# Summing the state products in pairs by a DMA from GpSimd ahead of their transposes, with five ring parts

## The chip, the cores and the metric

The kernel runs on one core of one Trainium2 chip. The metric is the device time of one execution in microseconds; a change of time is a ratio of medians. The core's engines are named here as the profile names them: PE (TensorE; PEld are its weight loads), DVE (VectorE), ACT (ScalarE), POOL (GpSimd) and SP (SyncE, which in this kernel only issues DMAs). Each engine works through its own program in order and waits on semaphores that the others raise.

## The reference

Four layers follow one another on `x` of shape (4 batches, 256 positions, 256 features), each added to `x`. The first is a selective state-space scan, the one that the change touches:

```python
xc  = causal_conv(in_proj_w @ ctx)                  # 256 channels e, 256 positions l
u   = silu(xc + conv_b)
dt_lo, Bm, Cm = split(x_proj_w @ u, [8, 16, 16])
delta = softplus(dt_proj_w @ dt_lo + dt_proj_b)
def step(state, xs):                                # state: 256 channels x 16 states n
    dA = exp(d_t[..., None] * A)
    state = state * dA + (d_t * u_t)[..., None] * B_t[:, None, :]
    y_t = einsum('ben,bn->be', state, C_t)          # a sum over the 16 states
y = (ys + D * u) * silu(z)
x = x + swapaxes(y)
# then, each added to x:
#   a mixture of 8 experts (a router takes the top 2), a projection and an RMS norm
#   attention weights from ctx applied to layernorm(x)
#   alpha-weighted low-rank maps (U, V) of layernorm(x)
```

All of it is float32.

## The kernel before, in words

**Tiling.** A batch `b` (0 to 3) has its 256 channels in two halves `h` of 128 partitions, and 256 positions in the free dimension. The scan layer is done for a batch at a time. The other three layers are done for a unit `j` at a time (0 to 7), which is half of a batch's positions on 128 partitions; units 2b and 2b+1 can start when batch b's scan layer has been added to `x` (`x1`, L469).

**The scan of one batch** runs over the 16 states n, each on tiles of 128x512 (two halves by 256 positions):
- ACT computes `dA = exp(delta * A_n)` into PSUM bank n % 2 (L615), POOL computes `dBu = du * B_n` (L460), DVE runs the recurrence along the free dimension in place in the PSUM bank (L806).
- DVE multiplies the states by `C_n` into `hC[n % 2]` (L819, called g below).
- PE transposes the four 128x128 blocks of `hC` into the PSUM bank `yT`, accumulating over the states (L997, called gT below), so that the sum over n is made in PSUM. The skip term D*u opens that accumulation (`skip`).
- When gT of all states is in, DVE multiplies by the gate (`y`, L826) and POOL adds `x` (L469).

`dBu`, `hC` and `dA` have two buffers each: POOL's `dBu` of state n waits for the recurrence of state n-2, ACT's `dA` of state n for g of n-2, DVE's g of state n for gT of n-2.

**B and C rows.** They are the same for all channels, so each is broadcast to 128 partitions by a DMA from HBM. A ring `Brep`, `Crep` of six parts holds them, each part 4 states (512 KB for B and 512 KB for C). Part p may be loaded when the states of part p-6 have been used. SP issues these loads, and behind them in the same program the load of the late weights (`late_sb`) and the stores of the results.

**The order.** Nothing is scheduled at run time. A table `WHEN` gives for each of the five engines the number at which each piece of each batch or unit stands in its program, and `run` emits the pieces in that order. So scan pieces of batch b+1 stand among the unit pieces of batch b on every engine. The pieces named below are, on PE: `expert` c (one of four chunks of seven matmuls of 512 columns, two experts each), `combT`, `proj`, `xn1T`, `xn2T`, `xn3T`, `h1`, `lg2`; on DVE: `eg` (product of an expert chunk, L746), `scan`, `g`; on POOL: small normalisation pieces (L427, L430), `esum` (sums of expert chunks, L503 and L506), `gates`, `xn1b`, `ynw`.

Of the kernel before, what the change touches and what calls it, by code (L numbers as in the profile page):

```python
# [45 lines left out]
RING = 6  # L46
# [17 lines left out]
        "x": ((0,),), "BC_rows": ((1, 6, 13, 17),),  # L64
        "BC": ((2, 8, 14, 19), (4, 9, 15, 20), (5, 11, 16, 21), (7, 12, 18, 22)), "late": ((3,),),
        "eb_rows": ((10,),), "store": ((23, 24, 25, 26, 27, 28, 29, 30),),
    },
    "pool": {
        "g_rstd": ((0, 1, 19, 27),), "du": ((2, 16, 45, 76),),
        "dBu": ((3, 21, 50, 81), (4, 22, 51, 83), (5, 23, 52, 87), (6, 26, 56, 89), (7, 28, 59, 90), (8, 29, 60, 94),  # L70
# [4 lines left out]
        "esum": ((38, 57, 75, 92, 109, 122, 132, 140), (40, 58, 78, 95, 111, 124, 133, 141)),  # L75
        "ynw": ((46, 64, 88, 105, 119, 129, 135, 144),), "yrms": ((47, 65, 91, 106, 118, 131, 137, 145),),
        "a_rstd": ((54, 73, 98, 110, 125, 134, 139, 146),), "b_rstd": ((61, 85, 108, 117, 130, 138, 143, 147),),
    },
    "act": {
        "uth": ((0, 12, 37, 81),), "dtBC": ((1, 15, 43, 86),), "sp_abs": ((2, 17, 46, 91),),  # L80
        "sp_pos": ((3, 19, 48, 89),), "sp_exp": ((4, 23, 49, 98),), "zn": ((5, 9, 40, 79),),
        "sp_log": ((6, 27, 66, 102),), "zth": ((7, 20, 50, 97),),
# [86 lines left out]
def build(nc, early, late, experts, expert_b, dt_projT, ctxT, x, out):  # L169
    with ExitStack() as stack:  # L170
# [987 lines left out]
```

## Time and profile before

| | us |
|---|---|
| median of 3 runs (258.36 to 261.4) | 260.0 |
| the profiled execution, device time | 260.5 |
| its span in the trace | 258.7 |
| outside the span (260.5 - 258.7) | 1.8 |

| engine | busy us | share of the span |
|---|---|---|
| PE | 223.5 | 86% |
| DVE | 203.4 | 79% |
| ACT | 186.5 | 72% |
| POOL | 168.7 | 65% |

The profile's page gives for each engine its busy time, and the same in 40 equal slices of 6.5 us. DMA-issuing instructions are not counted as busy. The view of windows gives busy time for chosen stretches. The recurrence (L806) runs from 26.4 to 191.8 us; that stretch is called the scan stage here, and what follows the tail.

### The profile page before, as it was taken

The page shows a single profiled execution, that of the slowest core. Times are in us where ns is not written, and L with a number is a line of the kernel's source. Part 1 is how long each engine was busy: PE and PEld are TensorE (multiplying, and loading weights), DVE is VectorE, ACT ScalarE, POOL GpSimd, SP SyncE. Part 2 cuts the span into 40 slices and gives each one's busy share as a digit, 9 for nine tenths or more (in the row PEclk, how much of TensorE's full clock was granted, in tenths as well). Part 3 has the DMA queues.
Part 4 walks back from the last instruction along what each step waited for, and adds up shares of the span by engine and source line. Part 5 has one row for each costly group of instructions (what it writes and reads, how often), then busy time and mean ns, then how long its engine had stood idle before and what let it go on. Part 6 is the DMA issues. An engine that isn't in the chain of part 4 may idle for free. (4 is left out here: it accounts for less than half of the span.)

```text
span 258.7 us, 4024 instructions
## 1 busy us (share of the span) xinstructions
PE 223.5 (86%) x1132; PEld 170.6 (66%) x1132; DVE 203.4 (79%) x396; ACT 186.5 (72%) x438; POOL 168.7 (65%) x236
## 2 busy tenths in 40 slices
PE   8682967649679898999999989999999999989884
PEld 5451744438457676858767876887877869777562
DVE  2188879999999999999999999999996354445422
ACT  2239367875689999999999799599569485674340
POOL 3016825578598898899789799888767554380400
PEclk9955577777988999999999999999999999999999
DMA  7939819472049000049720000000000000000001
GB/s 258 403 124 367 340 38 291 168 206 121 0 111 345 39 1 3 1 104 340 312 64 0 21 3 1 0 4 20 1 0 23 0 0 24 0 3 20 23 0 41
DMA packets 7526, 24.70 MB, mean 95 GB/s; under 512 B 1224, under 2 KB 2896, under 8 KB 7120
## 3 DMA queue, kind: packets, MB, share of 16 engines
q1 hardware_dynamic: 7504, 24.44, 26.9%
q8 instruction: 9, 0.15, 0.2%
q14 instruction: 13, 0.11, 0.1%
HBM read 23.24 MB, written 1.18 MB: 94 GB/s over the span
## 5 line engine op out<-in xcount | busy, mean ns | idle before, releaser
L460 POOL TENSOR_TENSOR dBu<-du,Brep 128x512 f32<-128x512 f32 x64 | 82.4, 1296 | 19.1 <-DVE dA L806 18.9
L806 DVE TENSOR_TENSOR_SCAN dA<-dA,dBu 128x512 f32<-128x512 f32 x64 | 77.2, 1217 | 0.7 <-POOL dBu L460 0.2
L615 ACT ACTIVATE dA<-delta,negA_n 128x256 f32<-128x256 f32 x128 | 55.0, 466 | 10.6 <-DVE hC L819 10.2
L997 PE MATMUL yT<-early_sb,hC 128*128 128x128 f32 x256 | 40.7, 292 | 6.7 <-DVE hC L819 6.4
L819 DVE TENSOR_TENSOR hC<-dA,Crep 128x512 f32<-128x512 f32 x64 | 42.8, 678 | 3.2 <-PE yT L997 2.6
L997 PEld LDWEIGHTS yT<-early_sb,hC 128*128 128x128 f32 x256 | 31.0, 149 | 16.1 <-DVE hC L819 11.8
L629 ACT ACTIVATE ew_raw<-ew_raw,whalf 128x256 f32<-128x256 f32 x64 | 35.0, 594 | 4.5 <-POOL whalf L496 3.5
L746 DVE TENSOR_TENSOR ew_raw<-hE,ew_raw 128x512 f32<-128x512 f32 x32 | 21.6, 679 | 11.0 <-ACT ew_raw L629 10.9
L916 PE MATMUL hE<-ew_hi,xh 128*128 128x512 f32 x64 | 28.8, 450 | 1.0 <-DVE ew_raw L746 0.7
L916 PE MATMUL hE<-ew_lo,xh 128*128 128x512 f32 x64 | 25.5, 398 | 0.0
L916 PE MATMUL hE<-ew_hi,xl 128*128 128x512 f32 x64 | 25.4, 398 | 0.0
L916 PE MATMUL pP<-ctx,early_sb 128*128 128x256 f32 x64 | 18.9, 459 | 4.5 <-DVE gate L778 3.9
L916 PEld LDWEIGHTS pP<-ctx,early_sb 128*128 128x128 f32 x64 | 14.7, 236 | 8.6 <-DVE gate L778 4.3
L624 ACT ACTIVATE ew_raw<-hE 128x512 f32<-128x512 f32 x32 | 18.7, 583 | 1.3 <-PE hE L916 1.2
L916 PEld LDWEIGHTS hE<-ew_hi,xh 128*128 128x128 f32 x64 | 12.3, 193 | 6.1 <-DVE ew_raw L746 3.8
L916 PEld LDWEIGHTS hE<-ew_lo,xh 128*128 128x128 f32 x64 | 12.2, 191 | 2.9
L427 POOL TENSOR_TENSOR grstd<-gmv,neg_half 128x2 f32<-128x2 f32 x4 | 3.2, 811 | 16.1 <-DVE gmv L755 14.4
L916 PEld LDWEIGHTS hE<-ew_hi,xl 128*128 128x128 f32 x64 | 12.4, 194 | 2.0 <-issue 0.2
L916 PE MATMUL hE<-eb_rows,ones2r 128*128 128x512 f32 x32 | 12.5, 391 | 0.0
L506 POOL TENSOR_TENSOR ew_raw<-ew_raw 128x512 f32<-128x512 f32 x8 | 10.2, 1273 | 2.9 <-DVE ew_raw L746 2.8
L427 POOL TENSOR_TENSOR brstd<-bmv,neg_half 128x1 f32<-128x1 f32 x8 | 4.6, 579 | 11.0 <-DVE bmv L742 10.9
L503 POOL TENSOR_TENSOR ew_raw<-ew_raw 128x512 f32<-128x512 f32 x8 | 10.3, 1287 | 2.2 <-DVE ew_raw L746 2.1
(179 smaller groups left out, 471.5 us busy)
## 6 DMA issues: line engine op xcount, KB each, us to landing
Brep<-BC_rows SPq DMA_DIRECT2D x16, 512.0 KB, 7.1
Crep<-BC_rows SPq DMA_DIRECT2D x16, 512.0 KB, 8.0
ew_raw<-experts SPq DMA_DIRECT2D x1, 2048.0 KB, 9.7
late_sb<-late SPq DMA_DIRECT2D x1, 1950.0 KB, 9.9
xin<-x SPq DMA_DIRECT2D x1, 1024.0 KB, 11.7
out<-xout SPq DMA_DIRECT2D x8, 128.0 KB, 1.9
early_sb<-early SPq DMA_DIRECT2D x1, 763.0 KB, 4.5
ctx<-ctxT SPq DMA_DIRECT2D x1, 512.0 KB, 6.0
```

The costliest lines, as they stand in the source:

```text
L427: nc.gpsimd.tensor_tensor(dst, src, neg_half[:, 0:src.shape[-1]], ALU.pow).then_inc(done.sem, 1)
L460: nc.gpsimd.tensor_tensor(dBu[:, n % 2], du[:, b % 2], rows(Brep, b, n).unsqueeze(1).to_broadcast([P, H, L]), ALU.mult).then_inc(dBu_done. ...
L503: nc.gpsimd.tensor_tensor(esum, eg[:, 0], eg[:, 1], ALU.add).then_inc(esum_done.sem, 1)
L506: nc.gpsimd.tensor_tensor(esum, esum, eg[:, c], ALU.add).then_inc(esum_done.sem, 1)
L615: i = fn(halves(dA[n % 2][:, :])[:, h], delta[:, b % 2, h], ACT.Exp, scale=negA_n[:, h * DS + n:h * DS + n + 1])
L624: fn(eth[:, c], hE[(c + 1) % 2][:, :], ACT.Tanh, scale=0.5).then_inc(eth_done.sem, 1)
L629: i = fn(eth[:, c, k * D:(k + 1) * D], eth[:, c, k * D:(k + 1) * D], ACT.Identity, scale=w, bias=w)
L746: v.tensor_tensor(eg[:, c], hE[(c + 1) % 2][:, :], eth[:, c], ALU.mult).then_inc(eg_done.sem, 1)
L806: v.tensor_tensor_scan(out=dA[n % 2][:, :], data0=dA[n % 2][:, :], data1=dBu[:, n % 2].rearrange("p h l -> p (h l)"), initial=0.0, op0=ALU ...
L819: v.tensor_tensor(hC[:, n % 2], halves(dA[n % 2][:, :]), rows(Crep, b, n).unsqueeze(1).to_broadcast([P, H, L]), ALU.mult).then_inc(g_done. ...
L916: return nc.tensor.matmul(out_, lhsT, rhs, start=first, stop=last, **kw)
L997: i = nc.tensor.matmul(halves(yT[:, :])[:, k, h * P:(h + 1) * P], hC[:, n % 2, h, k * P:(k + 1) * P], ident, is_transpose=True, start=Fals ...
```

## The change

- DVE writes the product g of an even state into one of three buffers `pairs`, and that of the odd state behind it into one of two buffers `odd`.
- POOL then issues a DMA that adds `odd` into `pairs` in SBUF (256 KB, accumulate on write). It waits for the odd product ahead of it. There are 8 such adds per batch, 32 in all.
- PE waits for the add to land and transposes only the sum: 8 gT per batch in place of 16.
- An even product waits for gT of the sum three pairs back, an odd product for the add of two pairs back.
- The two new buffer sets take 5 x 4 KB per partition in place of 2 x 4 KB; the ring of B and C goes from six parts to five.
- The table `WHEN` is new for every engine.

```diff
-RING = 6
+RING = 5
+PAIRS = DS // 2
+SUMS = 3
...
     "pool": {
...
+        "add": ((8, 35, 71, 120), (11, 40, 80, 122), (14, 43, 87, 131), (17, 48, 90, 133), (20, 55, 92, 139), (25,
+            57, 101, 144), (30, 66, 108, 150), (29, 65, 107, 149)), "x1": ((34, 70, 115, 155),),
...
-        hC = sb("hC", [P, 2, H, L])
-        warm = hC[:, 0, 0]
+        pairs = sb("pairs", [P, SUMS, H, L])
+        odd = sb("odd", [P, 2, H, L])
+        warm = pairs[:, 0, 0]
...
+                for n in range(PAIRS):
+                    if (b := at("add", n)) is None:
+                        continue
+                    k = b * PAIRS + n
+                    wait(pool, g_done, b, 2 * n + 2)
+                    nc.gpsimd.dma_start(pairs[:, k % SUMS], odd[:, k % 2], accum_op=ALU.add).then_inc(odd_added[k % 2].sem, 16)
...
-                    if n >= 2:
-                        wait(dve, gT_done, b, n - 1)
+                    k = b * PAIRS + n // 2
+                    if n % 2:
+                        wait(dve, odd_added[k % 2], k // 2 - 1)
+                        product = odd[:, k % 2]
                     else:
-                        wait(dve, gT_done, b - 1, DS - 1 + n)
-                    v.tensor_tensor(hC[:, n % 2], halves(dA[n % 2][:, :]),
+                        if k >= SUMS:
+                            wait(dve, gT_done, (k - SUMS) // PAIRS, (k - SUMS) % PAIRS + 1)
+                        product = pairs[:, k % SUMS]
+                    v.tensor_tensor(product, halves(dA[n % 2][:, :]),
                                     rows(Crep, b, n).unsqueeze(1).to_broadcast([P, H, L]), ALU.mult).then_inc(g_done.sem, 1)
...
-                for n in range(DS):
+                for n in range(PAIRS):
                     if (b := at("gT", n)) is None:
                         continue
-                    wait(pe, g_done, b, n + 1)
+                    q = b * PAIRS + n
+                    wait(pe, odd_added[q % 2], q // 2)
                     for k in range(H):
                         for h in range(H):
-                            i = nc.tensor.matmul(halves(yT[:, :])[:, k, h * P:(h + 1) * P], hC[:, n % 2, h, k * P:(k + 1) * P], ident,
-                                                 is_transpose=True, start=False, stop=n == DS - 1 and k == h == H - 1, skip_group_check=True)
+                            i = nc.tensor.matmul(halves(yT[:, :])[:, k, h * P:(h + 1) * P], pairs[:, q % SUMS, h, k * P:(k + 1) * P], ident,
+                                                 is_transpose=True, start=False, stop=n == PAIRS - 1 and k == h == H - 1, skip_group_check=True)
```

The first two places are POOL's program. In batch 3, from the `dBu` of state 10 on, before:

```order
L460 TENSOR_TENSOR dBu<-du,Brep 128x512
L510 TENSOR_TENSOR ynw<-xn1b,late_sb 128x256
L427 TENSOR_TENSOR yrms<-yss,neg_half 128x1
L460 TENSOR_TENSOR dBu<-du,Brep 128x512
L427 TENSOR_TENSOR brstd<-bmv,neg_half 128x1
L430 TENSOR_SCALAR bshift<-bmv,brstd 128x1
L503 TENSOR_TENSOR ew_raw<-ew_raw 128x512
```

and of the change, around the `dBu` of states 9 to 12 of the same batch:

```order
L473 DMA pairs<-odd 128x512
L465 TENSOR_TENSOR dBu<-du,Brep 128x512
L473 DMA pairs<-odd 128x512
L465 TENSOR_TENSOR dBu<-du,Brep 128x512 x2
L493 TENSOR_TENSOR xn1b<-xn,late_sb 128x256
L514 TENSOR_TENSOR ew_raw<-ew_raw 128x512
L465 TENSOR_TENSOR dBu<-du,Brep 128x512
L473 DMA pairs<-odd 128x512
```

The adds now stand between the `dBu` that DVE's next recurrences need; everything behind an add waits for its product and for its issue.

At the end of the last batch, POOL's rows from `ynw` of unit 4 to `x1` of batch 3, before:

```order
L510 TENSOR_TENSOR ynw<-xn1b,late_sb 128x256
L487 TENSOR_SCALAR w<-gth 128x1
L488 TENSOR_SCALAR w<-gth 128x1
L492 TENSOR_SCALAR pick<-late_sb,topf,w 128x8
L493 TENSOR_SCALAR pick<-late_sb,topf,w 128x8
L496 TENSOR_TENSOR whalf<-pick 128x8
L469 TENSOR_TENSOR x<-y,xin 128x512
```

and of the change:

```order
L521 TENSOR_TENSOR ynw<-xn1b,late_sb 128x256
L473 DMA pairs<-odd 128x512 x2
L432 TENSOR_TENSOR yrms<-yss,neg_half 128x1
L514 TENSOR_TENSOR ew_raw<-ew_raw 128x512
L493 TENSOR_TENSOR xn1b<-xn,late_sb 128x256
L517 TENSOR_TENSOR ew_raw<-ew_raw 128x512
L480 TENSOR_TENSOR x<-y,xin 128x512
```

The last two adds are issued one behind the other, that of pair 7 first (the table has 149 for it and 150 for pair 6), so both wait for the product of state 15; it is so in every batch.

PE's program at the end of the last batch (hC or pairs into yT are gT, seven rows into hE are one `expert` chunk, ew_raw into pA or pP is `combT`), before:

```order
L997 MATMUL yT<-early_sb,hC 128x128 x8
L1004 MATMUL pA<-early_sb,x 128x128 x2
L1004 MATMUL pB<-early_sb,xn 128x128 x2
L916 MATMUL hE<-ew_hi,xh 128x512
```

and of the change:

```order
L931 MATMUL hE<-eb_rows,ones2r 128x512
L1013 MATMUL yT<-early_sb,pairs 128x128 x8
L1020 MATMUL pB<-early_sb,xn 128x128 x2
L1020 MATMUL pA<-early_sb,x 128x128 x2
L1071 MATMUL pP<-early_sb,ew_raw 128x128 x8
L931 MATMUL pB<-xn3T,late_sb 128x128 x4
L931 MATMUL pP<-late_sb,combT 128x256 x2
L931 MATMUL pB<-late_sb,h 128x8 x2
L1020 MATMUL hE<-early_sb,xn 128x128 x2
```

Before, chunks 2 and 3 of unit 5 stood behind the last gT; now they stand ahead of it, and `combT` and `proj` of unit 5 stand ahead of `xn1T` of unit 6 (the last row).

## Rows read from the trace of the kernel before

**Rows 1.** The page, part 2: busy tenths in 40 slices.

```profile
PE   8682967649679898999999989999999999989884
DVE  2188879999999999999999999999996354445422
POOL 3016825578598898899789799888767554380400
```

**Rows 2.** Windows: stretch, length, busy us (count) by engine, PEclk, DMA share, GB/s.

```profile
core 0: us, PE busy (x) PEld busy (x) DVE busy (x) ACT busy (x) POOL busy (x), PEclk, DMA share, GB/s
26.00:68.00 42.00, 31.60 (x127) 23.13 (x127) 38.22 (x55) 27.43 (x63) 26.71 (x25) 0.74 0.52 178
68.00:110.00 42.00, 36.98 (x202) 28.74 (x201) 41.62 (x70) 38.71 (x90) 35.62 (x46) 0.96 0.24 77
110.00:152.00 42.00, 39.81 (x228) 30.87 (x227) 41.76 (x79) 39.27 (x93) 37.25 (x49) 1.00 0.38 130
152.00:192.00 40.00, 39.38 (x225) 31.45 (x224) 38.78 (x79) 31.52 (x82) 34.72 (x50) 1.00 0.01 4
192.00:225.00 33.00, 31.92 (x170) 24.95 (x168) 16.25 (x48) 24.27 (x57) 16.91 (x32) 1.00 0.03 9
225.00:259.00 34.00, 27.69 (x142) 20.20 (x141) 12.89 (x37) 13.66 (x36) 9.44 (x17) 1.00 0.05 16
```

**Rows 3.** Waits in the scan stage, 26 to 192 us: total, times, longest.

```profile
POOL dBu L460 <- DVE dA L806: 18.9, 21, 3.5
...
DVE hC L819 <- PE yT L997: 2.6, 3, 1.3
```

**Rows 4.** The page, part 5: groups of instructions.

```profile
L460 POOL TENSOR_TENSOR dBu<-du,Brep 128x512 f32<-128x512 f32 x64 | 82.4, 1296 | 19.1 <-DVE dA L806 18.9
L806 DVE TENSOR_TENSOR_SCAN dA<-dA,dBu 128x512 f32<-128x512 f32 x64 | 77.2, 1217 | 0.7 <-POOL dBu L460 0.2
...
L997 PE MATMUL yT<-early_sb,hC 128*128 128x128 f32 x256 | 40.7, 292 | 6.7 <-DVE hC L819 6.4
L819 DVE TENSOR_TENSOR hC<-dA,Crep 128x512 f32<-128x512 f32 x64 | 42.8, 678 | 3.2 <-PE yT L997 2.6
```

**Rows 5.** SP's timeline: start, duration of the DMA issue, what.

```profile
16.66 0.33 SPq L391 DMA_DIRECT2D Brep<-BC_rows  x1
17.03 0.43 SPq L391 DMA_DIRECT2D Crep<-BC_rows  x1
```

**Rows 6.** DMA issues of the stretch 16 to 17.2 us: KB, us to landing.

```profile
Brep<-BC_rows SPq DMA_DIRECT2D x1, 512.0 KB, 3.4
```

**Rows 7.** The page, part 6: DMA issues of the whole program.

```profile
Brep<-BC_rows SPq DMA_DIRECT2D x16, 512.0 KB, 7.1
...
late_sb<-late SPq DMA_DIRECT2D x1, 1950.0 KB, 9.9
...
out<-xout SPq DMA_DIRECT2D x8, 128.0 KB, 1.9
```

**Rows 8.** DVE's timeline at the end of the last batch: start, us, what.

```profile
191.68 1.27 DVE L819 TENSOR_TENSOR hC<-dA,Crep 128x512 f32<-128x512 f32 x2
...
193.86 0.68 DVE L826 SCALAR_TENSOR_TENSOR y<-yT,gate 128x512 f32<-128x512 f32 x1
```

**Rows 9.** PE's timeline there.

```profile
192.41 1.25 PE L997 MATMUL yT<-early_sb,hC 128*128 128x128 f32 x8
...
200.63 0.41 PE L1004 MATMUL hE<-early_sb,xn 128*128 128x128 f32 x2 [0.54 <-DVE ew_raw L746]
```

**Rows 10.** POOL's timeline: its first `dBu`, and two rows behind `y` of batch 3.

```profile
24.80 2.50 POOL L460 TENSOR_TENSOR dBu<-du,Brep 128x512 f32<-128x512 f32 x2
...
197.93 0.26 POOL L430 TENSOR_SCALAR mshift<-mmv,mrstd 128x1 f32<-128x1 f32 x1
```

**Rows 11.** Windows, the stretch in which the late weights and B parts move.

```profile
19.50:26.00 6.50, 1.51 (x5) 1.14 (x6) 5.66 (x12) 6.12 (x10) 4.30 (x6) 0.50 0.98 366
```

**Rows 12.** Source view of L645: count, ns min/median/max, first and last start.

```profile
L645 ACT ACTIVATE xn<-x,mshift,mrstd x8: 584/588/602, 70.8 to 209.5; 128x256 f32<-128x256 f32 x8
```

More of the change, by code:

```diff
@@ L63 @@
     "sp": {
-        "x": ((0,),), "BC_rows": ((1, 6, 13, 17),),
-        "BC": ((2, 8, 14, 19), (4, 9, 15, 20), (5, 11, 16, 21), (7, 12, 18, 22)), "late": ((3,),),
-        "eb_rows": ((10,),), "store": ((23, 24, 25, 26, 27, 28, 29, 30),),
+        "x": ((0,),), "BC_rows": ((1, 7, 13, 18),), "late": ((2,),),
+        "BC": ((3, 8, 14, 19), (4, 9, 15, 20), (5, 10, 16, 21), (6, 12, 17, 22)), "eb_rows": ((11,),),
+        "store": ((23, 24, 25, 26, 27, 28, 29, 30),),
     },
     "pool": {
-        "g_rstd": ((0, 1, 19, 27),), "du": ((2, 16, 45, 76),),
@@ new lines @@
+        "attT": ((35, 76, 130, 173),), "xn1": ((42, 60, 92, 107, 143, 165, 187, 200),),
+        "xh": ((44, 65, 96, 121, 146, 168, 190, 202),), "gth": ((50, 70, 104, 131, 150, 175, 191, 203),),
+        "silu": ((53, 77, 108, 135, 152, 178, 193, 207), (55, 78, 112, 137, 156, 179, 194, 209), (58, 85, 114, 139,
+            159, 182, 197, 213), (61, 89, 116, 142, 162, 183, 198, 215)),
+        "combT": ((68, 98, 120, 148, 176, 185, 201, 218),), "yss": ((74, 101, 126, 154, 180, 188, 205, 221),),
@@ L118 @@
[L118 to L119 removed]
+        "u": ((0, 26, 67, 128),), "experts_hi": ((1,), (2,), (3,), (5,), (7,), (8,), (14,), (44,)),
+        "experts_lo": ((4,), (6,), (11,), (12,), (15,), (17,), (59,), (75,)), "g_stats": ((9, 10, 19, 60),),
+        "delta": ((13, 41, 104, 165),), "gate": ((16, 39, 93, 149),), "split_small": ((18,),),
@@ new lines @@
+        "scan": ((20, 58, 118, 193), (22, 61, 123, 201), (23, 65, 126, 205), (27, 71, 132, 210), (29, 74, 137, 221),
[6 rows of a table added]
+            117, 192, 276)), "amax": ((48, 105, 162, 217),), "arec": ((50, 110, 179, 241),),
+        "gated": ((64, 125, 208, 283),), "m_stats": ((66, 69, 129, 133, 211, 218, 285, 301),),
+        "m_mv": ((68, 81, 131, 142, 213, 226, 286, 302),), "xl": ((73, 101, 147, 182, 223, 257, 291, 312),),
+        "logit": ((79, 103, 153, 186, 227, 262, 292, 314),), "top": ((80, 106, 155, 194, 228, 264, 293, 315),),
@@ L120 @@
+        "lrec": ((191, 232, 273, 297, 329, 341, 349, 355),), "xout": ((198, 240, 278, 310, 331, 343, 354, 356),),
     },
     "pe": {
[7 rows of a table removed]
-        "expert": ((39, 58, 83, 109, 133, 164, 182, 199), (42, 59, 88, 116, 138, 165, 183, 200), (45, 69, 98, 123,
-            143, 172, 186, 203), (47, 72, 101, 124, 144, 173, 189, 204)),
-        "combT": ((51, 75, 107, 136, 154, 178, 193, 210), (53, 77, 108, 137, 155, 179, 195, 213)),
[5 rows of a table removed]
+        "xc": ((0, 4, 17, 47),), "dtBC": ((1, 6, 22, 53),), "dt": ((2, 7, 24, 56),), "zT": ((3, 10, 29, 60),),
@@ L137 @@
+        "skip": ((5, 21, 51, 105),),
[3 rows of a table added]
+        "logit": ((25, 40, 65, 85, 107, 127, 150, 165),),
+        "expert": ((26, 41, 66, 88, 108, 126, 151, 166), (28, 44, 71, 90, 112, 133, 152, 167), (31, 52, 74, 97, 114,
+            137, 156, 173), (33, 54, 75, 100, 117, 138, 157, 174)),
+        "combT": ((36, 59, 79, 104, 130, 143, 160, 178), (38, 61, 80, 106, 132, 144, 161, 181)),
[5 rows of a table added]
     },
@@ L342, in build @@
         amax_done, aexp_done, arec_done, att_done, attT_mm, attT_done = (sig(n) for n in ("amax_done", "aexp_done", "arec_done", "att_done", "attT_mm", "attT_done"))
-        dA_done, dBu_done, h_done, g_done, gT_done = (sig(n, DS) for n in ("dA_done", "dBu_done", "h_done", "g_done", "gT_done"))
+        dA_done, dBu_done, h_done, g_done = (sig(n, DS) for n in ("dA_done", "dBu_done", "h_done", "g_done"))
+        gT_done, odd_added = sig("gT_done", PAIRS), [sig("odd_added_even", 16), sig("odd_added_odd", 16)]
         g_shift, m_shift, a_shift, b_shift = (sig(n) for n in ("g_shift", "m_shift", "a_shift", "b_shift"))
```

51 lines of the change are left out of this document (21 added, 30 removed), and 48 rows, old and new, of the table WHEN.

## The prediction

> **What bounds the kernel now.** I read the busy slices first. DVE is at 9 tenths from slice 7 to slice 29 and PE is there for most of the same time and on to the end [rows 1], so no single share of the span answers. The windows then split it into a scan stage and a tail [rows 2]. In the three windows from 68 to 192 us DVE is busy 41.62 of 42, 41.76 of 42 and 38.78 of 40 us: the scan stage is paced by DVE. PE is busy 36.98, 39.81 and 39.38 us of the same, close behind, and POOL 35.62, 37.25 and 34.72 us. In the tail, 192 to 259, PE is busy 31.92 + 27.69 = 59.6 of 67 us and DVE 29.1: there PE and the chain through the last two units set the time. The waits of the scan stage show who has slack: POOL waited 18.9 us for the recurrence ahead of its dBu, and DVE only 2.6 us for gT [rows 3].
>
> So what PE is relieved of in the scan stage is not what sets that stage. It counts only where DVE waited for gT, or where PE work of the tail is done earlier.
>
> **What the change removes.** 128 of the 256 transposes of gT go. Their busy time of 40.7 us [rows 4] is halved, -20.3 us of PE. DVE keeps all its 64 recurrences (77.2 us) and 64 products (42.8 us) [rows 4]: its work in the scan stage is the same. The direct gain on the path is DVE's 2.6 us of waiting for gT [rows 3], nearly all in the first batch, where PE has a granted clock of 0.74 [rows 2]. I take -2.0, since the products now wait for adds and sums instead. In PE's order only chunks 2 and 3 of unit 5 pass from behind the last gT to ahead of it. They need DVE's products of chunks 0 and 1, which stand behind the last g in both kernels, so they do not leave the tail: they only fill the time in which the adds land.
>
> **What it adds on POOL.** 32 DMA issues of a 128x512 tile, in order among the dBu. The trace has no DMA issued by POOL, so I bound one issue. From below: SP issues a DMA of 128 rows in 0.33 to 0.43 us [rows 5]. From above: POOL's own pass over a 128x512 tile takes 1.30 us, the 1296 ns of dBu [rows 4]. POOL makes the DMA's row entries by its own program, as it makes dBu, and not by SP's means, so the nearer row is the upper one; I take 1.1 us, a choice and not a measurement.
>
> The page titled DMA: Bandwidth & Descriptors in the Trainium skill, section Latency and other measured facts, puts about 1 us on the emission of a DMA issued from GpSimd. With 1.0 in place of 1.1 the total below would be 268.6; no run here shows it yet.
>
> Per window, with 8 adds of 8.8 us, POOL needs 26.71 + 8.8 = 35.5 of 42 us, 35.62 + 8.8 = 44.4 of 42, 37.25 + 8.8 = 46.05 of 42, and 34.72 + 8.8 = 43.5 of 40 [rows 2]. The first window has room; the others grow by 2.4, 4.05 and 3.5, together +10.0 us. It assumes POOL packed full, where before it waited 18.9 us for DVE [rows 3]; any wait that stays comes on top. What is late next: behind each add stands the dBu of the next recurrence, so DVE's recurrence waits for POOL, then g, then ACT's dA. At 0.4 us an issue (3.2 us a window) no window overflows and the term is 0. At 1.3 us (10.4) it is 4.0 + 5.65 + 5.1 = +14.8. The point where it starts is (42 - 37.25) / 8 = 0.6 us.
>
> **What it adds between g and gT.** The sum is there only when the DMA has landed. The nearest rows: a 128 KB store lands in 1.9 us [rows 7], a 512 KB load on idle queues in 3.4 us [rows 6]. An add moves 256 KB but reads two tiles, 512 KB, so I take 3.4. In mid-batch this is hidden: a pair takes 166/32 = 5.2 us on average, an odd buffer is reused after two pairs and a sum after three. At the end of a batch it is not. Both last adds are issued behind product 15. Before, the last g ended at 191.68 + 1.27 = 192.95 and y began at 193.86 [rows 8], 0.9 us. Now it is 2 x 1.1 + 3.4 + 1.25 for two gT [rows 9] = 6.9 us, 6.0 later. In batches 0 to 2 some 5 us of DVE work (two recurrences of 1.22 and products of 0.68, [rows 4]) stand between, so at most 1 to 2 us each show; POOL is the slower there and I count them in it.
>
> After batch 3 there is no further scan. Unit 6's first transpose came at 200.63, held 0.54 us by a product of unit 5 [rows 9]; its own input had the last scalar (mshift) at 198.2 [rows 10], and one ACT pass of 0.59 behind it [rows 12], so it could have come at 199.0, 5.1 us after y. Now y is at 199.9 on that scale and the transpose at about 205, 4.3 later. PE is not idle for all of it: both expert chunks of unit 5, combT and proj of unit 5 stand ahead now, work that PE did later before. The tail of 67 us has 59.6 of PE work in either kernel, so I take +2.5, with 0 (all filled) and +5 (nothing filled, late landing) as ends.
>
> **What costs nothing.** Ring of five: part p waits for part p-5, four parts of four states ahead of its use; at 2.6 us a state (166/64) that is 41 us, and a B part lands in 7.1 us [rows 7]. If landings took five times that it would show. The late weights (1950 KB) now pass ahead of the first B part on SP's queue: at the 366 GB/s of those microseconds [rows 11] that is 5.3 us more before B, which landed at 16.66 + 3.4 = 20.1 [rows 5, 6]; dBu began at 24.80 [rows 10], so it is hidden but for 0.6.
>
> **Sum.** Against the profiled execution of 260.5 (0.5 above the median): 260.5 - 2.0 + 10.0 + 2.5 = 271.0 us.
>
> **The rivals.**
> 1. POOL's issue is as cheap as SP's, up to 0.6 us. For: the same kind of instruction. Against: POOL has no hardware row in this trace for it, and even a 128x1 piece takes it 0.26 [rows 10]. Then POOL fits everywhere; the end of the last batch is 2 x 0.4 + 3.4 + 1.25 - 0.9 = 4.6 later, mostly filled, +1: 260.5 - 2 + 1 = 259.5, no change. Chance 0.20, a tenth of it faster.
> 2. The other side, faster: PE's relief opens the scan stage. DVE was idle 166 - 160.4 = 5.6 us there (38.22 + 41.62 + 41.76 + 38.78 busy, [rows 2]); if all of it was the crowding on PE, and adds cost at most 0.6, it is 260.5 - 5.6 + 1 = 256. It decides from an issue below 0.6 us and a landing below 3.4. Against: only 2.6 of the 5.6 is put down to gT [rows 3]. Chance 0.10.
> 3. Late landings. B parts land 7.1 us after issue in the median and 3.4 on idle queues [rows 6, 7], because several parts go out at once; the DMA engines are busy 0.52, 0.24 and 0.38 of the first three windows [rows 2]. If adds sent then land in 8 to 10 us, an odd product waits beyond its two pairs (7.6 us in the first batch, two recurrences and two products a pair, 1.1 of it issue) by 2 to 3 us, two or three adds in each of the three windows of this kind, against the other's waits, some +6 on top of the forecast, 277. Chance 0.12.
>
> The Trainium skill's page Collectives: The Full Stack, section The bandwidth ceiling: the fold count and why AG ≠ RS ≠ AR, says that a DMA which adds needs two source reads and so runs at about half the rate of a copy. It speaks for rival 3 in the bursts; by my rows the second read is already in the 3.4 us.
>
> **How the numbers follow.** Forecast 0.58 (own range 265 to 283: issue 0.9 to 1.6 us; at 1.6 POOL's three windows give 6.4 + 8.05 + 7.5 = 22), rival 1 0.20, rival 2 0.10, rival 3 0.12. The range 258 to 283 leaves out rival 2 and the dearest issues. About 1% is what a measurement of this kernel can tell from no change: faster 0.12 (rival 2 and 0.02 of rival 1), same 0.18, slower 0.70.
>
> **What would show it.** In the profile after: the sum of gT near 20 us; POOL's DMA issues about 1.1 us apart from what stands ahead; DVE's recurrences waiting for dBu (0.2 us before, [rows 4]) by some 10 us in all, from 68 us on; the last recurrence at about 200 in place of 191.8; y of batch 3 some 6 us behind the last g; landings of 3 to 4 us. It is wrong if POOL issues in well under 0.6 us, if DVE stays at 41 of 42 us in the middle windows, or if DVE waits for adds and not for dBu.

## The result, and the profile after

| | before | after |
|---|---|---|
| median of 4 runs, us | 259.69 (258.36 to 261.4) | 290.27 (289.04 to 292.04) |
| the profiled execution, us | 260.5 | 290.95 |
| its span, us | 258.7 | 289.1 |
| PE, DVE busy, us | 223.5, 203.4 | 218.9, 223.7 |
| ACT, POOL busy, us | 186.5, 168.7 | 187.7, 196.3 |

The ratio is 1.119, with a 95% interval of 1.1138 to 1.1242. The forecast was 271.0 with a range of 258 to 283: the sign was right, the size was not.

Two things that stand ahead of the prediction need putting right. The new buffers take 5 x 2 KB per partition in place of 2 x 2 KB (128x512 of float32 is 2 KB a partition), not 4 KB each. And the profile does count the DMA issues of POOL as busy time, unlike those of SP: after, POOL has 268 instructions where it had 236, and the 32 more are its issues.

The page after, part 2, where [rows 1] show before:

```profile
PE   7534563448798796597777959998688599999885
DVE  2178999899898989899898999899998545444422
POOL 3027669769799969669777879979898564553310
```

DVE is still at 8 and 9 tenths from slice 4 to slice 31. PE has left it: 3 to 7 tenths in many slices where it had 8 or 9. The groups that answer to [rows 4], and those that changed most:

```profile
L465 POOL TENSOR_TENSOR dBu<-du,Brep 128x512 f32<-128x512 f32 x64 | 89.2, 1412 | 15.7 <-DVE dA L817 15.5
L817 DVE TENSOR_TENSOR_SCAN dA<-dA,dBu 128x512 f32<-128x512 f32 x64 | 77.5, 1218 | 1.3 <-ACT dA L626 1.3
...
L1013 PE MATMUL yT<-early_sb,pairs 128*128 128x128 f32 x128 | 22.7, 313 | 15.3 <-DMA pairs<-odd 15.3
...
L473 POOL DMA_DIRECT2D pairs<-odd x32 | 29.6, 956 | 2.2 <-DVE odd L834 1.8
...
L834 DVE TENSOR_TENSOR odd<-dA,Crep 128x512 f32<-128x512 f32 x32 | 21.9, 684 | 3.4 <-DMA pairs<-odd 3.0
```

The transposes went from 40.7 to 22.7 us. An issue on POOL takes 0.96 us. No recurrence waits for `dBu`; it does not stand among the releasers of L817 at all. The page's DMA part, beside [rows 7]:

```profile
pairs<-odd POOLq DMA_DIRECT2D x32, 256.0 KB, 3.6
```

The scan stage, now cut at the start of each kernel's first recurrence and the end of its last product, and the tail behind it. Windows of before and then of after, columns as in [rows 2]:

```profile
26.40:192.95 166.55, 148.18 (x779) 114.29 (x778) 160.96 (x280) 137.46 (x327) 133.91 (x166) 0.92 0.29 97
192.95:258.70 65.75, 58.79 (x306) 44.74 (x304) 28.20 (x84) 36.99 (x91) 26.34 (x49) 1.00 0.04 13
```

```profile
30.06:220.22 190.16, 143.99 (x653) 109.97 (x651) 176.84 (x275) 139.38 (x326) 157.14 (x193) 0.83 0.49 118
220.22:289.10 68.88, 58.93 (x304) 45.00 (x304) 30.89 (x84) 35.28 (x89) 29.27 (x54) 1.00 0.08 20
```

The 30.4 us between the spans are 3.7 in the start (first recurrence at 30.06 in place of 26.40), 23.6 in the scan stage and 3.1 in the tail. Of the 23.6, DVE's busy time makes 15.9 (176.84 - 160.96) and its idle time 7.7 (13.3 in place of 5.6). But DVE has the same instructions in both kernels. So some of them became longer. The view by group says which, before and then after:

```profile
L866 DVE SCALAR_TENSOR_TENSOR x<-ynw,yrms,x 128x256 f32<-128x256 f32 x8 | 3.8, 476 | 2.4 <-POOL yrms L427 2.3
...
L769 DVE SCALAR_TENSOR_TENSOR u<-uth,uhalf 128x512 f32<-128x512 f32 x4 | 2.7, 682 | 5.9 <-ACT uhalf L549 5.9
```

```profile
L881 DVE SCALAR_TENSOR_TENSOR x<-ynw,yrms,x 128x256 f32<-128x256 f32 x8 | 12.1, 1508 | 6.0 <-POOL yrms L432 5.8
L780 DVE SCALAR_TENSOR_TENSOR u<-uth,uhalf 128x512 f32<-128x512 f32 x4 | 7.1, 1764 | 7.3 <-ACT uhalf L560 6.4 <-PE yT L931 0.9
```

The first is called `x2` below, the second `u`. Both read two tiles of SBUF. So do `gap` (3.3 to 5.4 us) and `delta` (2.7 to 4.6). Over the whole program the four grew by 16.7 us. The recurrence, which reads PSUM and SBUF, kept its 1218 ns, and the products their 680. The timeline of both engines around one `u` shows what a stretched one stands beside:

```profile
35.19 1.07 POOL L473 DMA_DIRECT2D pairs<-odd  x1
35.39 2.74 DVE L780 SCALAR_TENSOR_TENSOR u<-uth,uhalf 128x512 f32<-128x512 f32 x1
36.02 1.55 POOL L465 TENSOR_TENSOR dBu<-du,Brep 128x512 f32<-128x512 f32 x1
```

`u` begins during an issue and ends at 38.13, 0.56 behind the end of the `dBu` that follows the issue (37.57). A `delta` at 149.21 does the same (2.56 long, the `dBu` ends at 151.21, `delta` at 151.77). The next `u`, at 76.26, also beside an issue, but with a 128x1 piece and not a `dBu` behind it, takes 0.69. The Trainium skill, page SBUF — State Buffer, section Who interferes with whom, states that a DVE instruction with two SBUF inputs contends with a GpSimd instruction that reads SBUF, and that the ports they share are an exclusive lock; the trace agrees in that `u` ended only behind the `dBu` beside it. How much of the 15.9 us is of this kind, and whether it makes the time, the experiments below ask.

PE stands at landings, in its own order:

```profile
53.33 1.12 PE L1013 MATMUL yT<-early_sb,pairs 128*128 128x128 f32 x4 [6.29 <-DMA pairs<-odd]
```

### The profile page after: what moved, and what is told of

Same layout as the page of the kernel before. It is cut to its first block and busy times, and to the rows that moved or that the text cites. A ratio compares the mean times of both kernels' runs of the same rounds, so it can differ in the third digit from the quotient of the medians.

```text
span 289.1 us, 3799 instructions
## 1 busy us (share of the span) xinstructions
PE 218.9 (76%) x1004; PEld 166.4 (58%) x1004; DVE 223.7 (77%) x396; ACT 187.7 (65%) x438; POOL 196.3 (68%) x268
## 3 DMA queue, kind: packets, MB, share of 16 engines
q0 software_dynamic: 4608, 8.39, 16.8%
## 5 line engine op out<-in xcount | busy, mean ns | idle before, releaser
L465 POOL TENSOR_TENSOR dBu<-du,Brep 128x512 f32<-128x512 f32 x64 | 89.2, 1412 | 15.7 <-DVE dA L817 15.5
L817 DVE TENSOR_TENSOR_SCAN dA<-dA,dBu 128x512 f32<-128x512 f32 x64 | 77.5, 1218 | 1.3 <-ACT dA L626 1.3
L1013 PE MATMUL yT<-early_sb,pairs 128*128 128x128 f32 x128 | 22.7, 313 | 15.3 <-DMA pairs<-odd 15.3
L931 PE MATMUL hE<-ew_hi,xh 128*128 128x512 f32 x64 | 30.3, 473 | 4.2 <-DVE ew_raw L757 4.2
L473 POOL DMA_DIRECT2D pairs<-odd x32 | 29.6, 956 | 2.2 <-DVE odd L834 1.8
L1013 PEld LDWEIGHTS yT<-early_sb,pairs 128*128 128x128 f32 x128 | 17.4, 161 | 21.9 <-DMA pairs<-odd 18.7
L931 PE MATMUL hE<-ew_lo,xh 128*128 128x512 f32 x64 | 26.9, 420 | 0.0
L931 PE MATMUL hE<-ew_hi,xl 128*128 128x512 f32 x64 | 26.9, 420 | 0.0
L834 DVE TENSOR_TENSOR odd<-dA,Crep 128x512 f32<-128x512 f32 x32 | 21.9, 684 | 3.4 <-DMA pairs<-odd 3.0
L834 DVE TENSOR_TENSOR pairs<-dA,Crep 128x512 f32<-128x512 f32 x32 | 21.7, 679 | 0.9 <-DVE dA L817 0.5
L931 PEld LDWEIGHTS hE<-ew_hi,xh 128*128 128x128 f32 x64 | 13.2, 206 | 8.4 <-DVE ew_raw L757 6.1
L881 DVE SCALAR_TENSOR_TENSOR x<-ynw,yrms,x 128x256 f32<-128x256 f32 x8 | 12.1, 1508 | 6.0 <-POOL yrms L432 5.8
L931 PEld LDWEIGHTS hE<-ew_lo,xh 128*128 128x128 f32 x64 | 13.1, 205 | 3.2
L432 POOL TENSOR_TENSOR grstd<-gmv,neg_half 128x2 f32<-128x2 f32 x4 | 3.1, 778 | 16.8 <-DVE gmv L766 15.5
L931 PEld LDWEIGHTS hE<-ew_hi,xl 128*128 128x128 f32 x64 | 13.2, 207 | 1.9
L931 PE MATMUL hE<-eb_rows,ones2r 128*128 128x512 f32 x32 | 13.3, 414 | 0.0
```

Of the source, the lines that this page charges most:

```text
L432: nc.gpsimd.tensor_tensor(dst, src, neg_half[:, 0:src.shape[-1]], ALU.pow).then_inc(done.sem, 1)
L465: nc.gpsimd.tensor_tensor(dBu[:, n % 2], du[:, b % 2], rows(Brep, b, n).unsqueeze(1).to_broadcast([P, H, L]), ALU.mult).then_inc(dBu_done. ...
L473: nc.gpsimd.dma_start(pairs[:, k % SUMS], odd[:, k % 2], accum_op=ALU.add).then_inc(odd_added[k % 2].sem, 16)
L817: v.tensor_tensor_scan(out=dA[n % 2][:, :], data0=dA[n % 2][:, :], data1=dBu[:, n % 2].rearrange("p h l -> p (h l)"), initial=0.0, op0=ALU ...
L834: v.tensor_tensor(product, halves(dA[n % 2][:, :]), rows(Crep, b, n).unsqueeze(1).to_broadcast([P, H, L]), ALU.mult).then_inc(g_done.sem, 1)
L881: v.scalar_tensor_tensor(x2[:, :], ynw[:, :], yrms[:, :], x1_of(j), ALU.mult, ALU.add).then_inc(x2_done.sem, 1)
```

## The experiments

Three theories. **A**: POOL's issues, and DVE operations of two SBUF inputs that they stretch. **B**: the landing, at which PE (and the odd tiles) wait. **C**: what has nothing to do with the DMA: the new table `WHEN`, the start, the ring, the pairs. Ratios are against the kernel before on the same chip; us in the last column are (ratio - 1) x 259.7.

| run | median us | ratio, 95% interval | over before |
|---|---|---|---|
| changed kernel | 290.27 | 1.1190 (1.1138 to 1.1242) | +30.9 |
| no add | 271.61 | 1.0411 (1.0313 to 1.0508) | +10.7 |
| copy issued by SP | 273.86 | 1.0504 (1.0405 to 1.0604) | +13.1 |
| adds, one-input operations | 280.52 | 1.0794 (1.0706 to 1.0883) | +20.6 |
| before, one-input operations | 258.13 | 0.9986 (0.9952 to 1.0019) | -0.4 |
| issue only | 288.01 | 1.1009 (1.0916 to 1.1102) | +26.2 |
| new order, both transposed | 269.67 | 1.0324 (1.0234 to 1.0413) | +8.4 |
| no add, one-input operations | 265.87 | 1.0192 (1.0100 to 1.0284) | +5.0 |
| both transposed, one-input | 266.94 | 1.0347 (1.0266 to 1.0428) | +9.0 |
| before, 32 issues, one spare tile | 292.67 | 1.1145 (1.1024 to 1.1266) | +29.7 |
| before, ring of five | 259.28 | 0.9999 (0.9970 to 1.0029) | 0.0 |
| the same, 32 issues, two spare tiles | 276.25 | 1.0669 (1.0627 to 1.0711) | +17.4 |
| the same, 32 small issues | 283.14 | 1.0925 (1.0900 to 1.0949) | +24.0 |
| changed, start of before | 291.64 | 1.1231 (1.1192 to 1.1269) | +32.0 |
| old order, pairs, no add | 260.53 | 1.0069 (1.0033 to 1.0106) | +1.8 |
| old order, pairs and adds | 312.66 | 1.2105 (1.2029 to 1.2181) | +54.7 |

### The DMA taken away, or moved to SP

No add:

```diff
-                    wait(pool, g_done, b, 2 * n + 2)
-                    nc.gpsimd.dma_start(pairs[:, k % SUMS], odd[:, k % 2], accum_op=ALU.add).then_inc(odd_added[k % 2].sem, 16)
+                    pass
...
-                        wait(dve, odd_added[k % 2], k // 2 - 1)
...
-                    wait(pe, odd_added[q % 2], q // 2)
+                    wait(pe, g_done, b, 2 * n + 2)
```

> The changed kernel with no DMA add at all: the odd products are left out of the sums, POOL issues nothing, PE waits for the product and not for a landing. Order table, buffers and ring as changed. Three theories for the 290 us. A, the port: DVE operations with both inputs in SBUF (u, x2, delta, gap) are held while POOL has an add's issue and the dBu behind it under way; DVE's busy time grew by 20 us. B, the landing: PE stands in its order at a gT whose add has not landed (15.3 us of PE idle), and everything behind it comes late. C, the new order itself (table, ring of five, late weights and small splits moved ahead) is the dear part. A and B expect 257 to 264 us here, with DVE's busy time back near 204; C expects 275 or more.

In the copy run SP makes the transfer, merged into its loads:

```diff
+                    wait(sp, g_done, k // PAIRS, 2 * (k % PAIRS) + 2)
+                    sp.dma_start(pairs[:, k % SUMS], odd[:, k % 2]).then_inc(odd_added[k % 2].sem, 16)
```

> The adds' transfers are issued by SP as plain copies of the odd product over the sum (so the even products are left out), with the same waits of PE and DVE on their landing; POOL issues nothing. SP's copies are merged into its program by the products that they wait for. A (the port) expects 260 to 268 us and DVE busy 204 to 208. B (the landing) expects 280 us or more, PE idle at gT still near 15 us.

Measured 271.61 and 273.86, each between the ranges of its theories. The copy overwrites the even products, which are thus left out. So a transfer with all its waits, but not issued by POOL, costs 2.2 us; theory B is small with a landing as fast as this copy's, 2.3 us where the add took 3.6. And 10.7 us stay with no DMA at all, which neither A nor B has: C holds a third.

Issue only: POOL issues as changed, but into a spare tile, and PE waits for the product. The odd products are left out. POOL still waits for the odd product before it issues, and DVE for the landing of two pairs back before it writes an odd tile.

```diff
-                    nc.gpsimd.dma_start(pairs[:, k % SUMS], odd[:, k % 2], accum_op=ALU.add).then_inc(odd_added[k % 2].sem, 16)
+                    nc.gpsimd.dma_start(spare[k % 2], odd[:, k % 2], accum_op=ALU.add).then_inc(odd_added[k % 2].sem, 16)
...
-                    wait(pe, odd_added[q % 2], q // 2)
+                    wait(pe, g_done, b, 2 * n + 2)
```

> The changed kernel, but GpSimd's 32 accumulating DMAs add each odd product into a spare tile that nobody reads, and PE waits only for DVE's products, not for a landing. The odd products are thereby left out of y. POOL issues as before, DVE still waits for the DMA of two pairs ago before it writes an odd tile again. Theory A (POOL's issue, and the shared SBUF access that stretches DVE's operations of two SBUF inputs, is the large part; the landing is small): within 2 to 5 us of the changed kernel's 290, so 284 to 289. Theory B (PE standing at the landing is the large part, and the plain copy issued by SP only was cheap because it lands sooner than an accumulating one): 272 to 277, as without the DMA (271.6).

Measured 288.01, as A has it: over the run without the add the issue makes 15.5 us, and the landing that PE waits for adds 4.7 more, by ratios, with a few us of uncertainty. In the 15.5 are DVE's remaining waits for landings, 2.2 us in the profile. The scan stage of the run without the add and of this one, windows as above:

```profile
32.44:205.49 173.05, 137.37 (x653) 105.95 (x651) 164.76 (x275) 138.81 (x326) 130.94 (x163) 0.86 0.25 85
```

```profile
30.70:219.94 189.24, 139.53 (x653) 106.70 (x651) 177.93 (x275) 139.20 (x326) 156.84 (x193) 0.85 0.47 119
```

The stage grew by 16.2 and DVE's busy time by 13.2 of it, idle time by 3.0. (The profiled execution of the run without the add took 273.79, 2.2 over its median, so the comparison is good to some 2 us.) POOL is busy 156.84 of 189.24, its issues counted: it is not full. PE's granted clock is 0.86 and 0.85 in the two, so the clock doesn't make this difference.

### Operations that read one SBUF tile

```diff
-v.scalar_tensor_tensor(u[:, :, :], uth[:, :, :], 1.0, uhalf[:, :, :], ALU.add, ALU.mult)
+v.scalar_tensor_tensor(u[:, :, :], halves(pP[:, :]), 1.0, uhalf[:, :, :], ALU.add, ALU.mult)
...
-v.scalar_tensor_tensor(x2[:, :], ynw[:, :], yrms[:, :], x1_of(j), ALU.mult, ALU.add)
+v.scalar_tensor_tensor(x2[:, :], ynw[:, :], yrms[:, :], bank_a(j)[:, D:], ALU.mult, ALU.add)
...
-v.tensor_tensor(gap[:, :], top[:, 1:2], top[:, 0:1], ALU.subtract)
+v.tensor_scalar(gap[:, :], top[:, 1:2], top[:, 0:1], None, ALU.subtract)
```

(The semaphores at the ends of the lines are left out.) `u` and `x2` take one input from PSUM, `gap` takes it as a scalar; `delta` was left as it is. These kernels leave the residual out of `x2`, and `u` reads another tile than it should.

> The changed kernel, in which three DVE operations read one tile from SBUF in place of two: u takes its first input from PSUM, x2 its last input from PSUM (so the residual is left out), gap takes the first logit as a scalar operand. Adds as changed. A expects DVE busy 208 to 212 in place of 223.7 and 272 to 281 us. B and C expect 287 to 293.

> The control: the same three edits in the kernel before, which issues no DMA from POOL. There x2 takes 0.48 us and u 0.68 already. All theories expect within 1% of before (257 to 262 us); if it were over 3% faster, the edits of the other run would be a gain of their own.

Measured 280.52, 10.3 us below the changed kernel by ratios, and 258.13 in before, no difference. `u` is back at 684 ns and `x2` at 474, `delta` is still at 1264:

```profile
30.81:210.14 179.33, 136.56 (x651) 104.88 (x650) 163.66 (x275) 138.13 (x326) 156.27 (x193) 0.88 0.49 125
```

DVE's busy time in the scan stage fell by 13.2 us, and the stage became 10.8 shorter. So the lengthened operations are a cost in the changed kernel, and not only a sign. But before has another order, and is no control for the adds alone. The same edits in the new order with no DMA (the run "no add, one-input operations", below) took 5.7 us away too. So only 4.6 of the 10.3 us belong to the adds. Put the other way: with the one-input operations the adds still cost 15.6 us (1.0794 against 1.0192), where they cost 20.2 with the old ones (1.1190 against 1.0411). The scan stage of that run:

```profile
28.77:196.15 167.38, 132.58 (x653) 101.82 (x651) 159.84 (x275) 138.24 (x326) 130.12 (x163) 0.89 0.26 87
```

Against it the adds lengthen the stage by 12.0 us (179.33 - 167.38): 3.8 in DVE's busy time and 8.1 in its idle time, of which it waits 6.0 for the landing of an add before it writes an odd product:

```profile
DVE odd L834 <- DMA pairs<-odd: 6.0, 7, 1.9
```

With the old operations the adds lengthen it by 17.1 (190.16 - 173.05). So the two readings, 4.6 by ratios (good to some 4 us, as four runs enter it) and 5.1 by the stages, agree. Theory A is thus shown in part: the operations made shorter are worth about 5 of the adds' 20 us by time, though the held ones fill 12 to 13 us of DVE's busy time. With three of the four kinds no longer held, most of the price is still there, and more of it is idle time.

### The issue by itself, in the old order

The kernel before, with an issue behind every second `dBu` in POOL's loop:

```diff
+                    if n % 2:
+                        k = b * (DS // 2) + n // 2
+                        wait(pool, spare_added, k - 1)
+                        nc.gpsimd.dma_start(spare, halves(early_sb[:, 0:512]), accum_op=ALU.add).then_inc(spare_added.sem, 16)
```

> The kernel before, with its own order, in which GpSimd also issues 32 accumulating DMAs of 256 KB, one behind every second dBu, from a constant tile into a spare one; the results are those of before. It prices issue and sharing of SBUF by themselves, without the new order, with no wait of DVE or PE for a landing (POOL waits for the DMA before the last). POOL has 31.6 us idle in the 165.4 us of the scan stage, and 32 issues of 0.92 us are 29.4. Theory A (issue and stretched DVE operations cost what they cost in the changed kernel, some 16 us): 271 to 277. My forecast's step (POOL overfull by 10 us): 269. Theory C (an issue costs only where the new order puts it): 259 to 263. The lengths of u, x2 and delta in DVE's groups tell whether they are stretched here too.

Measured 292.67, beyond every expectation, and for a reason of my own making: with one spare tile POOL stood 24.3 us at the DMA before.

```profile
POOL ew_raw L469 <- DMA ew_raw<-early_sb: 24.3, 10, 6.1
```

The room for a second spare tile came from a ring of five, which was therefore measured alone.

> The kernel before with a ring of five parts in place of six and nothing else changed; it is the base of the two runs that follow. The forecast's step (the shorter ring costs nothing): 258 to 261. Rival (a part of B or C is now waited for at a batch's start): 262 or more, with DVE or POOL shown as waiting for Brep or Crep.

> The kernel before with a ring of five, in its own order, and 32 accumulating DMAs of 256 KB from GpSimd, one behind every second dBu, from a constant tile into two spare tiles by turns; a DMA is waited for two later, so that POOL should not stand at one as it did for 24.3 us in the run with one spare tile (292.7 in all). Results are those of before. Theory A (an issue costs what it does in the changed kernel, 16.4 for 32, by POOL's time and by stretched DVE operations): 271 to 277. The other reading (292.7 less its 24.3 of standing: the issue costs next to nothing in the old order, whose POOL items leave it room, and the new order is what makes it dear): 262 to 269.

The base and the 32 issues on it differ from the last edit by:

```diff
-RING = 6
+RING = 5
...
-                        wait(pool, spare_added, k - 1)
+                        wait(pool, spare_added[k % 2], k // 2 - 1)
```

The ring costs nothing (0.9999). The 32 issues cost 17.4 us (1.0669), close to the 15.5 in the new order. The scan stage of the ring of five alone, then with the issues:

```profile
28.12:194.39 166.27, 146.91 (x779) 113.73 (x778) 162.35 (x280) 137.45 (x327) 133.73 (x166) 0.93 0.28 98
```

```profile
26.11:208.27 182.16, 149.15 (x779) 115.25 (x778) 169.83 (x280) 137.92 (x327) 161.57 (x198) 0.92 0.54 136
```

Here the 15.9 us are 7.5 of busy time (among it `gap` 811 ns in place of 557 and `delta` 1080 in place of 674) and 8.4 of idle time, 4.0 of it DVE waiting for `dBu`:

```profile
DVE dA L814 <- POOL dBu L464: 4.0, 7, 1.1
```

So the sum is alike and its make-up differs with the order: idle time where an issue delays the next `dBu`, busy time where it catches a DVE operation.

The same with 64 elements of each partition:

```diff
-                        nc.gpsimd.dma_start(spare[k % 2], halves(early_sb[:, 0:512]), accum_op=ALU.add).then_inc(spare_added[k % 2].sem, 16)
+                        nc.gpsimd.dma_start(spare[k % 2][:, :, 0:32], halves(early_sb[:, 0:512])[:, :, 0:32], accum_op=ALU.add).then_inc(spare_added[k % 2].sem, 16)
```

> As the run before it, but each of the 32 DMAs adds only 64 elements of each partition (32 KB in place of 256 KB). If an issue's time on POOL goes by rows and not by bytes, it stays near 0.9 us and the time near that of the full size; if it goes by the number of pieces, it falls below 0.5 us and the time comes within 6 us of the kernel with the ring of five alone.

Measured 283.14: an eighth of the bytes, and 6.6 us dearer. The queue's packets and MB, and the issue group, of the full size and then of the small one:

```profile
q0 software_dynamic: 4608, 8.39, 17.7%
...
L470 POOL DMA_DIRECT2D spare<-early_sb x16 | 15.5, 967 | 2.2 <-DMA spare<-early_sb 2.2
```

```profile
q0 software_dynamic: 8704, 1.05, 6.7%
...
L470 POOL DMA_DIRECT2D spare<-early_sb x16 | 21.9, 1368 | 2.7 <-DMA spare<-early_sb 2.7
```

4608 / 32 is 144 packets a DMA at 0.97 us, 8704 / 32 is 272 at 1.37: two separate runs of 128 bytes a partition in place of one of 2 KB. Both expectations were off: in these two sizes an issue's time goes with the pieces, and not with the bytes.

### What is left: order, start and pairs

The new order with no DMA and both products transposed; a third buffer of odd products was needed:

```diff
-                    wait(pe, odd_added[q % 2], q // 2)
+                    wait(pe, g_done, b, 2 * n + 2)
-                    for k in range(H):
+                    for o in range(2):
+                        src = odd[:, q % SUMS] if o else pairs[:, q % SUMS]
+                        for k in range(H):
...
```

> The changed kernel's order of work, ring of five and start, but no DMA at all: PE transposes both products of a pair into y itself (8 transposes behind one wait in place of 4), with a third buffer of odd products. Nothing is left out. It has the matmuls of before and the order of after. Theory C1 (the new order alone costs the 12 us that the run without the add stood above before): 270 to 275. Theory C2 (these 12 us come from half the transposes being gone, which leaves PE idle more and its clock at the lower level): 259 to 265. Theory C3 (the pair structure saves as forecast, -2 us, and the start costs 3.7): 260 to 263, not to be told from C2 by the time, but by the granted clock, which C2 wants near the 0.927 of before.

Measured 269.67, just under C1's range. PE's granted clock over the span is 0.930, and 0.874 in the run with half the transposes, but the two are 1.0324 and 1.0411 with intervals that overlap: having the matmuls back does not cost, their absence does not gain, and it isn't a lower clock that makes the order dear.

> The order of before, with the pairs' tiles and half of the transposes, and no DMA: the odd products are left out of y, and PE takes the product of even number at the place where it took the odd one. It is to the first run without the add (271.6, new order) what the kernel before is to the changed one. If the new order is what made that run slow: 256 to 260, my forecast's saving of 2 being 257 to 258. If half the transposes cost by themselves (PE idle more, its clock lower): 262 to 272.

In PE's part of the table of before the gT of even number are left out:

```diff
+        'gT': ((7, 23, 57, 97), (9, 27, 61, 104), (11, 30, 67, 113), (14, 34, 74, 117), (15, 37, 76, 120),
+               (16, 42, 82, 128), (19, 48, 88, 135), (20, 50, 91, 137)),
```

Measured 260.53, ratio 1.0069, which is 1.8 us over before. Pairs and half transposes are worth nothing in the time, and the same in the new order is 10.7: the new order makes 8.9 of these. The run with both transposed, 8.9 longer than before in its profile (267.6 against 258.7), has 3.2 of them in the start, 4.7 in the scan stage (171.22 against 166.55, of which 3.7 are DVE's busy time) and 1.0 in the tail.

The run without the add, and the one with both transposed, were repeated with the one-input operations.

> The run without the add (no DMA, odd products left out), with the edits that let u, x2 and gap read only one SBUF tile (residual left out of x2, another tile read for u). Theory A2 (the new order puts more of DVE's operations of two SBUF inputs beside a dBu of POOL, whose end they wait for, and that is part of its 12 us): x2 took 870 ns in place of 476 there, u 1143 in place of 682, gap 335, so some 6 us of DVE's time go, and the time falls from 271.6 to 265 to 268. Theory C (the order costs through PE's waits and clock): 270 to 272.

> The new order with both products transposed and no DMA (269.7), with the edits by which u, x2 and gap read one SBUF tile (the residual left out of x2). If the new order costs because it puts these DVE operations beside a dBu: x2's 844 ns go to 476 and u's 1144 to 684, some 5 us of DVE, and the time to 262 to 265. If it costs by other waits: 268 to 270.

The first fell by 5.7 us by ratios (1.0411 to 1.0192), the second not at all (1.0324 to 1.0347, intervals of 0.009 each side). The 266.94 us of the second lie between the two ranges expected. But the two runs of a pair were on different chips, and other readings of the second pair did fall: its medians from 269.67 to 266.94, its scan stage in the profile from 171.22 to 168.27, and DVE's busy time from 211.0 to 205.8. So part of the order's cost, 3 to 6 us by the stages and perhaps nothing by the ratios of the second pair, is such operations beside a `dBu`; how much stays open.

> The changed kernel with the start of before: the late weights are issued behind the first B part, and the small splits stand just ahead of amax of the first batch in place of ahead of the first scan. All else as changed. The profile after has its first scan at 30.06 us where before has 26.40. If that difference goes straight to the end: 286 to 287.5; if the later work swallows it (the scan stage is bound by something that starts no earlier): 289 to 291.

```diff
-        "x": ((0,),), "BC_rows": ((1, 7, 13, 18),), "late": ((2,),),
-        "BC": ((3, 8, 14, 19), (4, 9, 15, 20), (5, 10, 16, 21), (6, 12, 17, 22)), "eb_rows": ((11,),),
+        "x": ((0,),), "BC_rows": ((1, 7, 13, 18),), "late": ((3,),),
+        "BC": ((2, 8, 14, 19), (4, 9, 15, 20), (5, 10, 16, 21), (6, 12, 17, 22)), "eb_rows": ((11,),),
...
-"split_small": ((18,),),
+"split_small": ((47,),),
```

Measured 291.64, no gain: the first recurrence came at 27.76 in place of 30.06, and the stage took it back (193.9 us in place of 190.2). Giving back the start gains nothing in the changed kernel.

At last the whole change with the order of before; the place of each add behind `dBu` 2q+3 is mine. In GpSimd's part of the table:

```diff
+          'add': ((7, 35, 73, 114), (10, 39, 78, 120), (13, 42, 85, 124), (16, 48, 89, 130), (19, 52, 93, 136),
+                  (23, 56, 99, 144), (27, 64, 103, 147), (31, 68, 107, 151)),
```

> The change without its new order: pairs, GpSimd's 32 adds into the product of the pair, the ring of five and the waits for the landing as changed, but every other item of DVE, ScalarE, GpSimd, PE and the SyncE queue stands where it stood before. The add of pair q is issued behind dBu 2q+3 (the last of a batch three items behind dBu 15), and PE transposes pair q one pair later than DVE made it (the last two together). Results exact. Theory (issue and stretched DVE operations 17, the landing 2, the new order 9 to 10, counted apart): 276 to 282, 9 to 14 below the changed kernel. Rival (the old order has no room for a landing, and PE and the odd tiles stand at each): 286 or more. My forecast of the whole change was 271.

Measured 312.66, the rival's case. The parts do not add up here: they would be 1.8 + 17.4 + 2 to 5. The waits of PE and of POOL in it show where it stands:

```profile
PE yT L1050 <- DMA pairs<-odd: 32.5, 11, 8.5
```

```profile
POOL pairs L510 <- DVE odd L871: 15.9, 13, 3.2
```

POOL stands 15.9 us at odd products before it may issue, and PE 32.5 us at landings, with the work of other units queued behind. PE's granted clock over its scan stage is 0.80, against 0.91 in the old order with pairs and no add, and PE is busy 150.5 us against 135.3 with the same 651 matmuls there. What is left over the parts, some 30 us, thus goes with the landing and PE's queue behind it; the shares weren't taken apart. The new order makes the whole change 22 us faster than the old one does. So its 8.9 us are not a loss beside the change: they go with more distance between product, add and transpose. It was tried with one placement of the adds; a better one in the old order is not excluded.

Nothing that was run beats the kernel before.

## Why the prediction was wrong, point by point

The way from before to after, by ratios: pairs +1.8, new order +8.9, issues +15.5, landing +4.7, together 30.9; each is good to some 2 or 3 us, and the split belongs to this way of stepping, as the parts do not add up in the old order. Against it stood -2.0 + 10.0 + 2.5 = 10.5.

- **"I take -2.0" for the wait at gT.** Missed by 4 in the time: the kernel was 1.8 us slower, not 2 faster. The wait did go: among DVE's waits of the old order with pairs and no add there is no gT. In the profile its scan stage is 2.2 shorter, as forecast (164.32 against 166.55 us), but begins 2.2 later (28.63 against 26.40). In the profiles of the other kernels with this start the first recurrence comes anywhere from 25.98 to 28.12, so the late begin need not be the change's. The rest of what PE was relieved of, 18 us in all, was worth nothing, as the first part of the prediction said.
- **"I take 1.1 us" for an issue.** Near: 0.96, and the `dBu` group went from 1296 to 1412 ns, 0.23 us more for each add. The record of an issue overlaps that of the `dBu` behind it, so the two don't simply add: POOL's whole busy time grew by 27.6 us, 0.86 an add. The Trainium skill's figure, about 1 us to the first byte by the emission, in the page DMA: Bandwidth & Descriptors (Latency and other measured facts), is near what the trace shows, 0.96.
- **"+10.0", POOL packed full.** This is the step that failed in its mechanism. POOL was busy 157 of 190 us, issues included, and no recurrence waited for `dBu`; in the three windows from 68 to 192 us that [rows 2] give for before, DVE is busy 38.01, 39.06 and 36.94 us, held operations included. In its place the runs show issues that cost 15.5 us, with 13.2 more of DVE busy time in the stage, above all operations of two SBUF inputs that are held while POOL issues and makes the next `dBu`. The forecast's "DVE keeps all its 64 recurrences ... its work in the scan stage is the same" held every DVE duration fixed, and these were not. Three of the four kinds made to read one tile, the adds still cost 15.6 us in place of 20.2. So these kinds' holding explains about 5 us by time; for the rest the runs show the price, and DVE's 6.0 us at landings, but no run parts it further, and it stays open. In the old order something of the forecast's mechanism is there: 8.4 us of DVE idle, 4.0 of it at `dBu`, and 7.5 of busy time beside it.
- **The order, which has no term in the sum.** The order views were read for where adds and chunks stand, and the rest of the new table was put at nothing without a reason. It costs 8.9 us without a DMA. This is the second failed step, and larger than the error in the issues' price (15.5 against 10.0).
- **"+2.5" in the tail.** Near: 68.88 - 65.75 = 3.1. `y` of batch 3 began 7.7 us behind the last product (227.89 against 220.22), forecast 6.9. The tail is 66.5 to 66.9 us in the five runs of the new order in which PE waits for no landing, so about 2 of the 3.1 come with the landing and 1 with the order.
- **"I take 3.4" for the landing.** 3.6 in the median. Rival 3, late landings, has something: PE's wait of 6.29 us in the first batch. Its price of 6 is near the 2 to 5 measured for all landings, but its own terms (2 to 3 us, two or three adds, three windows) give 12 to 27 and not 6, and the landings didn't take the 8 to 10 us that it asks for in the median.
- **The ring costs nothing.** Right, 0.9999. **The late weights, hidden but for 0.6**: the first recurrence came 3.7 late in the profile, and giving the old start back gained nothing.
- **What would show it wrong** named DVE waiting for adds and not for `dBu`. That is what the profile shows: 3.0 us for adds, none for `dBu`. The last recurrence came at 218.1, forecast about 200.

## What to carry to other kernels

Before work goes onto GpSimd beside a busy DVE, list the DVE operations that read two SBUF tiles and see what GpSimd does beside each: a sum of engine times with fixed durations misses what they hold each other up. Look at the mean duration of every group after a change, not only at waits; DVE was called busy here while it stood. Take the control for such an edit in the same order: one-input operations were worth 10.3 us with the adds, nothing in the kernel before, and 5.7 in the new order without adds, and only the last says what the adds' share is. And price a new order by running it without the new work: here it cost 9 us by itself, the change without it cost 55 (in the one placement of adds tried), and the matmuls that the change saved were on no path.

## What had not been expected

DVE operations of 0.68 us (`u`, `delta`) took 2.74 and 2.56 us when they began during a DMA issue of POOL with a `dBu` behind it, which is longer than the `dBu` (1.55) itself. It was so for six operations among `u`, `delta`, `gap` and `x2` that ran beside an issue followed by a `dBu`: they took 2.35 to 3.10 us, among them a `gap` of one column (2.42, where it takes 0.16 alone). In the run without the add none of the four kinds took more than 1.74. And an operation can pass: `delta` at 51.49, 0.17 us ahead of a `dBu` and with no issue, took 0.67, and that `dBu` 1.62. What decides which of the two is held was not tried. An accumulating DMA of 32 KB in 256 pieces of 128 bytes costs POOL 1.37 us to issue, more than one of 256 KB (0.97). And a plain copy of the same 256 KB, issued by SP, landed in 2.3 us where the add by POOL took 3.6; issuer and kind were changed together, so which of them makes the 1.3 us is open.
